# A decoder block: first loads and late softplus of the state-space stage moved, tile table moved, rows behind attention normalised by ScalarE

**Trace summary.** One profiled execution on the slowest core, in us unless ns is written; L12 is line 12 of the kernel. 1 busy time (PEld: TensorE's weight loads), 2 busy tenths in 40 slices (PEclk: granted clock), 3 DMA queues, 4 the chain that ended last, 5 costly groups with the idle time before them and its releaser, 6 DMA issues.

```text
span 1716.8 us, 38082 instructions
## 1 busy us (share of the span) xinstructions
PE 1645.8 (96%) x11304; PEld 1491.5 (87%) x11305; DVE 1300.7 (76%) x2688; ACT 946.6 (55%) x1643; POOL 870.4 (51%) x770
## 2 busy tenths in 40 slices
PE   7999986999998999999999998999999999999994
PEld 6777765989997888888888878999999999999994
DVE  7888867878885877777777777767777777777774
ACT  6788876778844334334334345555565565555552
POOL 1111125978962354354354363546666666666664
PEclk9999998999999999999999999999999999999997
DMA  4555556899954333332333344334445445445454
GB/s 151 191 190 190 190 193 212 242 267 268 268 219 149 117 125 103 116 130 101 118 130 101 116 151 120 58 63 101 99 100 112 94 99 116 95 96 115 96 104 104
DMA packets 149263, 240.79 MB, mean 140 GB/s; under 512 B 40960, under 2 KB 104640, under 8 KB 141008
## 3 DMA queue, kind: packets, MB, share of 16 engines
q1 hardware_dynamic: 122608, 203.58, 37.9%
q0 software_dynamic: 26592, 36.46, 11.9%
HBM read 132.30 MB, written 107.68 MB: 140 GB/s over the span
## 4 chain that ended last, share of the span: by engine, by line
PE 61%; DVE 3%; DMA 3%; issue 1%; POOL 0%; ACT 0%; another core or an unknown queue 0%; DVEq 0%; SPq 0%; ACTq 0%; POOLq 0%
PE block_banks L3094 22%; PE block_banks L3144 11%; PE block_banks L2985 5%; PE block_banks L2976 4%; PE block_banks L2899 4%; PE block_banks L2998 4%; PE block_banks L2920 2%; PE block_banks L3087 2%; PE block_banks L2931 2%; PE block_banks L2939 2%; PE block_banks L2887 1%; DMA attention_x<-x 1%; PE block_banks L2956 1%; DMA more<-back_y,back_token 1%; DMA attention_c_raw<-in_ctx_T 0%
## 5 line engine op out<-in xcount | busy, mean ns | idle before, releaser
L3094 PE MATMUL block_banks<-back_xe_T,back_w_split 128*128 128x256 f32 x3408 | 439.0, 285 | 1.5 <-DVE back_xe_T L2768 1.5
L3094 PEld LDWEIGHTS block_banks<-back_xe_T,back_w_split 128*128 128x128 f32 x3408 | 419.8, 193 | 1.9 <-issue 1.9
L2349 ACT ACTIVATE back_w_split<-back_w_gu 128x1024 fp32r x142 | 149.6, 1054 | 236.3 <-PE block_banks L3094 163.3
L3144 PE MATMUL block_banks<-back_w_down,back_he_T 128*128 x1680 | 213.1, 283 | 0.4 <-DVE back_w_down L2425 0.4
L2748 DVE TENSOR_TENSOR back_w_split<-back_w_gu,back_w_split 128x1024 fp32r<-128x1024 f32 x142 | 178.7, 1259 | 38.0 <-ACT back_w_split L2349 29.2
L3144 PEld LDWEIGHTS block_banks<-back_w_down,back_he_T 128*128 128x128 f32 x1680 | 206.6, 192 | 0.6 <-issue 0.6
L2185 POOL DMA_INDIRECT sorted<-back_x,back_slot x128 | 132.8, 1037 | 127.0 <-DVE back_slot L2571 79.8
L1582 PE MATMUL block_banks<-front_xn_T,front_w_in_parts 128*128 128x512 f32 x768 | 185.0, 396 | 2.5 <-DVE front_xn_T L1353 1.1
L1582 PEld LDWEIGHTS block_banks<-front_xn_T,front_w_in_parts 128*128 128x128 f32 x768 | 141.3, 188 | 39.7 <-DVE front_conv L1346 7.5
L2221 POOL DMA_INDIRECT acc<-back_y,back_token x71 | 112.3, 1581 | 120.4 <-DVE back_y L2787 115.4
L1346 DVE SCALAR_TENSOR_TENSOR front_conv<-block_banks,front_conv_wb,front_conv 128x508 f32<-128x508 f32 (+2 forms) x192 | 140.7, 740 | 33.3 <-ACT front_conv L1130 28.7
(11 more groups left out here) (290 smaller groups left out, 3480.4 us busy)
## 6 DMA issues: line engine op xcount, KB each, us to landing
back_xe<-sorted SPq DMA_DIRECT2D x72, 272.0 KB
gate_T<-front_gate_T SPq DMA_DIRECT2D x16, 1024.0 KB, 4.9
xc_T<-front_xc_T SPq DMA_DIRECT2D x16, 1024.0 KB, 5.8
front_xc_in<-xc_T SPq DMA_DIRECT2D x16, 1024.0 KB, 7.5
front_gate_in<-gate_T SPq DMA_DIRECT2D x16, 1024.0 KB, 6.0
front_c_rep<-c_parts SPq DMA_DIRECT2D x128, 64.0 KB, 5.4
front_rows_in<-in_x SPq DMA_DIRECT2D x16, 512.0 KB, 7.7
x<-front_x SPq DMA_DIRECT2D x16, 512.0 KB, 3.1
```

The costliest lines, as they stand in the source:

```text
L2349: nc.scalar.activation(w_split[:, r, 0, m].unsqueeze(1), w_gu[:, bass.ds(e, 1), m], ACT.Copy).then_inc(w_high_ready, 1)
L3094: op = nc.tensor.matmul(dst[:, part, c % 2 * WINDOW:(c % 2 + 1) * WINDOW], w_split[:, r, w_part, m, k * D_FF + c * P:k * D_FF + (c + 1) * ...
L3144: op = nc.tensor.matmul(ps_y[:, s, 0:D_MODEL], he_T[:, r, h_part, k, seq(s)], w_down[:, bass.ds(e, 1), w_part, k], start=(n == 0), stop=(n ...
```

**Timings so far.**

| what | value |
|---|---|
| time, median of 3 | 1718.99 us (1718.0 to 1720.59) |
| the profiled execution | 1718.62 us, its span 1716.8 us |
| PE busy | 1645.8 us (96%) |
| DVE, ACT, POOL busy | 1300.7, 946.6, 870.4 us |
| PE busy from 240 to 260, 260 to 280, 280 to 300 us | 14.64, 11.82, 14.85 of 20 us |
| PE busy from 560 to 980 us (attention steps) | 419.05 of 420 us |
| PE busy from 1020 to 1060 us (into the expert tiles) | 33.68 of 40 us |
| PE waits on DVE for the normalised rows `x2` (L2887) | 2.6 us in 2 waits |
| PE waits for the first loaded tile (L3087) | 3.1 us in 1 wait |

**Reference program.**

```python
# layer 1: state-space layer (512 inner channels, 16 states)
xz = (layernorm(x) * gamma + beta) @ W_in        # split into x_inner and z
x_conv = silu(causal_conv4(x_inner) + conv_b)
B, C, d = split(x_conv @ W_x);  delta = softplus(d)
h[t] = exp(delta[t] * A) * h[t-1] + delta[t] * B[t] * x_conv[t];  y[t] = C[t] . h[t]
x = layernorm(x + ((y + x_conv * D_skip) * silu(z)) @ W_out + x)
# layer 2: attention with rotary positions and a decay mask, no softmax
x = layernorm(x + (xpos(x @ W_q) @ xpos(ctx @ W_k).T * decay) @ (ctx @ W_v))
# layer 3: a shared expert and the best 2 of 8 experts for each token
x = layernorm(x + shared(x) + sum(w_e * expert_e(x)))
```

**Change tried.** SyncE issues the first loads one pair of groups earlier (in groups 12 and 13 in place of 14 and 15), between the stores of `xp` and of `gate_T`, and ahead of the load of `x_rows` for group 15. It waits for the last stores only at step 1. In the last group of the first stage VectorE does the last convolution ahead of its wait for GpSimd's softplus. The late softplus (eight sequences) moves on VectorE from between the skip additions of step 0 to behind `products` of group 1, and its two uses on TensorE move to step 1. In the third stage the normalised rows `x2` are written by ScalarE as `x * rstd + shift` in place of VectorE's `(x - mean) * rstd`; VectorE works out `shift`. `name_tiles` moves ahead of two remainders of the shared expert.

```diff
 # SyncE
-                    if last:
+                    if first:
                         load_first(u)
                     sp.wait_ge(gate_T_ready, KI * (g + 1) + 2)
                     sp.dma_start(d["gate_T"][g], gate_T[:, u]).then_inc(gate_stored[u], 16)
-            in_pairs(sp, body)
+            body(0, False)
+            with sp.Fori(1, PAIRS - 2) as pair:
+                body(pair, False)
+            body(PAIRS - 2, False, True)
+            body(PAIRS - 1, True)
             store_xc(GROUPS - 1, 1)
             store_xp(GROUPS - 1, 1)
-            for stored, each in ((xc_stored, 16), (gate_stored, 16), (xp_stored, 32)):
-                for u in range(2):
-                    sp.wait_ge(stored[u], each * PAIRS + 16)
+            groups_stored(PAIRS - 1)
...
                 if is_at(k, 1):
+                    groups_stored(PAIRS)
+                if is_at(k, LAST_GROUP - 1):
                     sp.wait_ge(delta_rows_ready, 1)
                     sp.dma_start(d["delta"]..., delta_rows)
 # ScalarE
-                if is_at(k, 0):
+                if is_at(k, 1):
                     segments(MOST, SEQS, 3)
                     act.wait_ge(delta_turned, 1)
                     nc.scalar.activation(delta_rows, ps_delta, ACT.Copy)
...
+            def normalize(a, u):
+                act.wait_ge(shift_ready, a + 1)
+                act.wait_ge(rstd_ready, a + 1)
+                act.wait_ge(sum_ready, 2 * (a + 1))
+                for s in range(GS):
+                    nc.scalar.activation(x2[:, u, s, 0:D_MODEL], sum_rows[:, s], ACT.Identity, scale=rstd[:, s:s + 1],
+                                         bias=shift[:, s:s + 1]).then_inc(x2_ready, 1)
 # VectorE, first and second stage
                     if last and u:
+                        convolve(g, u, 3)
                         dve.wait_ge(chain_step, W_STEPS + RATIO + SERIES_POOL)
                         delta_parts_of(0, MOST)
-                    convolve(g, u, 3)
+                    else:
+                        convolve(g, u, 3)
...
-                if is_at(k, 0):
-                    softplus_series(MOST, SEQS)
...
-                if is_at(k, 0):
-                    softplus_end(MOST, SEQS)
-                    delta_parts_of(MOST, SEQS)
-                    all_steps(MOST, SEQS)
...
 # behind products of group k + 1
+                if is_at(k, 0):
+                    softplus_series(MOST, SEQS)
+                    softplus_end(MOST, SEQS)
+                    delta_parts_of(MOST, SEQS)
+                    all_steps(MOST, SEQS)
 # VectorE, third stage
-            def normalize(a, u):
+            def shift_of(a):
+                nc.vector.scalar_tensor_tensor(shift, mean_var[:, :, 0], -1.0, rstd, ALU.mult, ALU.mult
+                                               ).then_inc(shift_ready, 1)
-                for s in range(GS):
-                    nc.vector.tensor_scalar(x2[:, u, s, 0:D_MODEL], sum_rows[:, s], mean_var[:, s, 0:1], rstd[:, s:s + 1],
-                                            ALU.subtract, ALU.mult).then_inc(x2_ready, 1)
...
+                if near_end:
+                    stats_of(a)
                 if expert and attention:
                     rest_h_s(g, 1)
                     rest_h_s(g, 2)
-                if near_end:
-                    stats_of(a)
                 if expert:
                     hidden(g, 3, ahead)
                     if not attention:
+                        name_tiles()
                         rest_h_s(g, 2)
                         rest_h_s(g, 3)
...
-                        name_tiles()
                         w_down_low(2)
 # TensorE, second stage: from step 0 to step 1, ahead of the output projection of group 0
+                if is_at(k, 1):
+                    pe.wait_ge(steps_ready, 2)
+                    pe.wait_ge(segment_ready, 2)
+                    segments(MOST, SEQS)
+                    pe.wait_ge(chain_step, W_STEPS + 2 * RATIO + SERIES_POOL + SERIES)
+                    nc.tensor.transpose(ps_delta, delta, ident).then_inc(delta_turned, 1)
+                    pe.wait_ge(segment_ready, 3)
+                    pe.wait_ge(delta_rows_ready, 1)
```

More of the change, by code:

```diff
@@ L726, in decoder_front @@
         ps_out_last = ps[:, 0:2].rearrange("p a (b c) -> p (a b) c", b=2)
-        ps_count, ps_delta = ps[0:1, 2, 0:1], ps[0:SEQS, 3, 0:T]
+        ps_count, ps_delta = ps[0:1, 2, 0:1], ps[0:SEQS, 4, 0:T]
         weights_loaded = sem("weights_loaded")
@@ L921, in load_first, with body @@
                 load_rows(u, u)
-            def body(pair, last):
+            def body(pair, last, first=False):
                 for u in range(2):
@@ L937, in body, with groups_stored @@
                     sp.dma_start(d["gate_T"][g], gate_T[:, u]).then_inc(gate_stored[u], 16)
-            in_pairs(sp, body)
+            def groups_stored(pairs):
+                for stored, each in ((xc_stored, 16), (gate_stored, 16), (xp_stored, 32)):
+                    for u in range(2):
+                        sp.wait_ge(stored[u], each * pairs + 16)
+            body(0, False)
[3 more added lines that the diff above has]
+            body(PAIRS - 1, True)
             store_xc(GROUPS - 1, 1)
             store_xp(GROUPS - 1, 1)
-            for stored, each in ((xc_stored, 16), (gate_stored, 16), (xp_stored, 32)):
-                for u in range(2):
-                    sp.wait_ge(stored[u], each * PAIRS + 16)
+            groups_stored(PAIRS - 1)
             same = None
@@ L953, in step @@
                 if is_at(k, 1):
+                    groups_stored(PAIRS)
+                if is_at(k, LAST_GROUP - 1):
                     sp.wait_ge(delta_rows_ready, 1)
                     sp.dma_start(d["delta"].rearrange("(b t) -> b t", b=SEQS), delta_rows).then_inc(delta_stored, 16)
-                if is_at(k, LAST_GROUP - 1):
                     sp.wait_ge(x1_stored[0], 32)
@@ L1707, in step @@
                     pe.wait_ge(choice, 5)
-                if is_at(k, 1):
-                    pe.wait_ge(delta_rows_ready, 1)
                 if is_at(k, LAST_GROUP):
@@ L1737, in step @@
                     op.then_inc(out_done, 1)
[L1738 to L1741, removed]
                 if there(k + 2) and not is_at(k, -2):
@@ L1747, in step @@
                     early_sums(g)
[L1748 to L1751, removed]
                 if is_at(k, LAST_GROUP + 1):
@@ L1849, in decoder_back @@
         rstd = at("rstd", small + 2.1875, [P, GS])
+        shift = at("shift", small + 2.28125, [P, GS])
         w_row = at("w_row", 194.6875, [P, 2, SUBS])
@@ L1920, in decoder_back @@
         rstd_ready = sem("rstd_ready")
+        shift_ready = sem("shift_ready")
         x2_ready = sem("x2_ready")
@@ L2200, in step @@
                     pool.wait_ge(mean_ready, GS * (a + 1))
+                    if not is_at(a, 0):
+                        pool.wait_ge(x2_ready, GS * a)
                     pool.sem_inc(pool_passed, 1)
@@ L2282, in round_c @@
                 nc.scalar.activation(c_T[:, 0], c_raw, ACT.Copy).then_inc(c_high_ready, 1)
+            def normalize(a, u):
+                act.wait_ge(shift_ready, a + 1)
+                act.wait_ge(rstd_ready, a + 1)
+                act.wait_ge(sum_ready, 2 * (a + 1))
+                if not early(a):
+                    act.wait_ge(scattered[u], 8 * TOP_K * GS * (a - u))
+                for s in range(GS):
+                    nc.scalar.activation(x2[:, u, s, 0:D_MODEL], sum_rows[:, s], ACT.Identity, scale=rstd[:, s:s + 1],
+                                         bias=shift[:, s:s + 1]).then_inc(x2_ready, 1)
             def high_h_s(g, i):
@@ L2337, in step @@
                     round_x1(a + 1)
+                if attention:
+                    normalize(a, attention[1])
             in_steps(act, step)
@@ L2458, in sum_rows_of @@
                 rows = x1_first if is_at(a, 0) else x1
+                if not is_at(a, 0):
+                    dve.wait_ge(x2_ready, GS * a)
                 for s in range(0, GS, 2):
@@ L2472, in stats_of, with name_tokens @@
                     nc.vector.bn_aggr(mean_var[:, s], stats[:, s]).then_inc(mean_ready, 1)
-            def normalize(a, u):
+            def shift_of(a):
                 dve.wait_ge(rstd_ready, a + 1)
                 dve.wait_ge(mean_ready, GS * (a + 1))
+                if not is_at(a, 0):
+                    dve.wait_ge(x2_ready, GS * a)
+                nc.vector.scalar_tensor_tensor(shift, mean_var[:, :, 0], -1.0, rstd, ALU.mult, ALU.mult
+                                               ).then_inc(shift_ready, 1)
+            def name_tokens(a, u):
                 if not early(a):
                     dve.wait_ge(scattered[u], 8 * TOP_K * GS * (a - u))
-                for s in range(GS):
-                    nc.vector.tensor_scalar(x2[:, u, s, 0:D_MODEL], sum_rows[:, s], mean_var[:, s, 0:1], rstd[:, s:s + 1],
```

(10 more changed lines are left out.)

**Effect.** The kernel now needs 0.55% more time.

The changed kernel takes 1729.51 us (median of 4, 1726.33 to 1730.82) against 1719.79 us (median of 4, 1718.0 to 1720.8) of the kernel before: a ratio of 1.0055, 95% interval 1.0043 to 1.0067. It is slower by 9.7 us (0.55%), clear of the noise. The profiled execution took 1726.33 us, its span is 1724.5 us.

The account below looks back on a forecast made before the run. The prediction took TensorE to bound the kernel, busy 1645.8 of 1716.8 us. From 1719 us it took 8 us of gains and added 5 us of loss, about 1716 us, with a range of 1710 to 1722 us.

Parts of the forecast that it names:

- The mechanism: End of first stage: group 15's rows, loaded behind 3.5 MB, land at about 219 us; VectorE stands 6 us, PE loses 5.
- Seam, the convolution: Last group of the first stage: convolution ahead of the wait for GpSimd's softplus brings the step sizes about 2 us sooner.
- Seam, the late softplus: Second stage, step 0: softplus moved behind products of group 1, for which PE waits 4.65 us; 4 us of gain counted.
- SyncE freed: Second stage: SyncE no longer held by the last stores, saving 1 us of a wait for a loaded group.
- the tile table: The tile table comes about 1 us sooner, counted among the gains.
- the row norm: Ends of the attention stage: four ScalarE rows take longer than four of VectorE, costing up to 0.5 us.
- The danger: First stage: late row load and late stores behind it stop it 12 us, not 5; kernel 1723 us; slower given 0.17.
- the gain of 8 us: Sum of the gains claimed for convolution, late softplus, freed SyncE and earlier tile table: together 8 us.

**Why the prediction was wrong.**

**The main cause.** The change issues the first loads of the second stage in groups 12 and 13 of the first stage. That puts 3.5 MB of transfers (3.7 million bytes) ahead of the 0.5 MB of rows that VectorE needs next. Those rows were issued 7 us later and landed 12.1 us after their issue (211.21 to 223.34 us), where the same load took 5.7 us before. VectorE stood 10.52 us, PE waited 10.09 us and then ran 24 products 1.5 us slower. By itself the move made the kernel before 11.2 us slower (1733.49 against 1722.33 us). Taken out of the changed kernel, it left 1718.46 us, 3.9 us faster than before. With nothing but the load of the rows put ahead of the first loads, the changed kernel was level with the kernel before (1721.87 against 1722.33 us). So the place of this one load costs some 10 us. The 3.4 us that then still separate it from 1718.46 us are in part a second price of the early bytes: the stores of the gates landed late behind them, and PE waited 4.1 us for that, of which 2.0 were left at the first output projection.

**The mechanism was forecast, its size was not.** The prediction named this very load and had it issued at about 211 us, which came true to 0.2 us. It had it landing at about 219 us and charged 6 us of waiting to VectorE and 5 to PE. The step that failed is the time of the 3.5 MB: a landing 8 us behind the issue, where 12.1 were measured, and with it a loss of 5 us, where the first stage lost 12.4. From 215 to 225 us the transfers moved 355 GB/s at a share of 0.99. The 4.2 million bytes from the first large load to the end of the rows take 11.8 us at that rate. From the issue of that first load (208.90 us) to the landing of the rows it was 14.4 us, which is 11.8 and about what a transfer of 64 KB takes from issue to landing there, 2.5 us; other transfers shared the time, 4.9 million bytes in all. The trace of the kernel before already had such a row: behind the same three loads, one pair of groups later, the store of the gates was issued at 238.80 us and landed 12.6 us after its issue. A wait of 10 us in place of 5, with the slower products behind it, turns the sum from a gain into a loss. The Trainium skill ("DMA: Bandwidth & Descriptors", Queues, rings and completion order) says that each DMA engine takes the descriptors of a ring in the order of the ring. The trace agrees: the store ahead of the rows landed at 222.0 us, and the rows at 223.3.

**The wait was charged without the clock.** Behind the wait the granted clock was 0.68 as a mean from 225 to 235 us, against 1.00 in the same work before: part of that stretch ran at the lower level, 1.2 GHz. 24 products took 7.53 us in place of 6.02. The Trainium skill ("TensorE: Matmul & The Clock Gate", Part 1) states that "the default state is throttled, and activity releases the throttle"; the trace agrees, as the granted clock fell while PE stood still (0.81 as a mean from 215 to 225 us) and rose again only after PE had worked once more.

**Seam, the convolution: right.** Taking the last convolution ahead of the wait for GpSimd was to bring the step sizes 2 us sooner. They came 2.2 us sooner: VectorE began them 8.1 us behind the start of the last 12 projections before, and 5.9 after. PE's last `xp` products came 3.4 us sooner (8.92 and 5.53 us behind the same start), but PE then waited 1.00 us for the step sizes, and its first products with them came 2.6 us sooner (9.7 and 7.2 us). The `xp` products came at the same 5.53 us with the loads put back, and at 8.93 us in the kernel that had the early loads alone.

**Seam, the late softplus: wrong.** It was put at 4 us. From the last `xp` products to the first output projection PE took 43.58 us before and 43.63 us after. From its first products with the step sizes it took 42.8 and 42.0 us, so at most 0.8 us was gained. The products of group 1 did come earlier on this stretch: PE reached the sums that wait for them 30.5 us behind the last `xp` products in place of 32.6. But from these sums to the first output projection PE then took 13.1 us in place of 11.0. The softplus now stood on VectorE ahead of the skip additions of step 1, and its last use, now ahead of the first output projection, made PE wait 2.52 us for two small copies of ScalarE. The gain was given back within one step, as the part that was moved still had to be done before the same output projection.

**SyncE freed, the tile table and the row norm: small.** The 1 us that PE waited for a loaded group in the second stage's first steps (1.03 us at 290.21 us) is gone after the change, but the stretch around it is no shorter. The tile table, put at 1 us, gave some 2: PE waited 0.5 to 0.9 us for the first loaded tiles in three traces with the table early, and 2.2 to 3.1 in three with it late. ScalarE's row norm was put at up to 0.5 us, and left out of the sum: PE's waits for the normalised rows were 3.7 to 3.9 us with ScalarE and 2.0 to 2.6 with VectorE, so it cost 1 to 2 us. The two nearly cancel: with the third and fourth stage of the kernel before, the changed kernel measured the same (ratios 1.0062 and 1.0055 to the kernel before, intervals that overlap).

**Range and chances.** The danger was written down, with 12 us of stop and 1723 us, but as the less likely case, and the range ended at 1722 us, short of it. The stop came out at 12.4 us. The measured time is even beyond 1723, since the gain of 8 us that was set against it was only some 4: that is what the change gave with the early loads taken out of it.

**What to carry to other kernels.**

That a queue has idle time on average doesn't make an early load free. Ask which small transfer with a near reader is issued behind it. As an estimate of its landing, count from the issue of the first large transfer, and take the bytes up to the end of the small one over the rate that the trace shows in such a burst (here 4.2 million bytes over 355 GB/s, 11.8 us) plus the time of a small transfer (2.5 us), not the usual latency of the small one. Better still, look for the same burst elsewhere in the trace. Small transfers that the running stage needs go first, as measured here; that its stores should also go ahead of the loads of the next stage follows from ScalarE's wait for them, but no run tried it. A piece of work that is moved off one wait is a gain only if it leaves the path to the next common point, not if it stands before it again one step later.

**What was not expected of the hardware.**

- SyncE's own issue slowed: one issue of a small transfer took 4.40 us behind the burst (214.88 us), where 0.43 us is usual, and everything after it was issued later too. The kernel before shows it as well, with 2.35 us at 241.10 us behind its own burst.
- The start of the third stage took PE 23.88 us before and 27.83 us after, from the first products of `W_v` to the rows `x2` of group 0 (512.44 to 536.32 us and 521.09 to 548.92 us). The same stretch took 26.20 and 26.18 us in the other two traces in which VectorE normalised the rows, and 27.62 and 24.20 us in the other two in which ScalarE did. PE's wait for the rows at its end was at most 0.6 us with VectorE and 1.3 to 1.5 with ScalarE, so about 1 us belongs to the change. The rest goes with the clock: the granted clock from 520 to 540 us was 0.91 before, 0.71 after and 0.97 in the trace with 24.20 us, and the first 16 products of `turned_qk` took 2.02 us in that last trace and 3.75 in the changed kernel. What makes the clock differ there from trace to trace no run shows.
